# A fused four-layer graph network: whole row stripes, block pairs, and three of four gate products on GpSimd

## The diff under test

A row stripe is loaded by one DMA of 1 MB instead of two of 512 KB; it is issued behind column block 0, once all four blocks of the stripe that held its buffer are used. TensorE takes a stripe as blocks 0 and 1, both last-layer pieces, blocks 2 and 3, and both K products of the stripe before. VectorE takes add 0, the gate multiply of block 3 of the stripe before, add 1, low halves 0 and 1, the degree of the stripe before, adds 2 and 3, low halves 2 and 3. GpSimd multiplies blocks 0, 1 and 2 by the gate, and ScalarE sums all three.

```diff
...
@@ -339,11 +339,10 @@
                              adj[bass.ds(b, 1), q * W:(q + 1) * W, bass.ds(i * P, P)]
                              .rearrange("a (t p) c -> p (a t) c", p=P)).then_inc(col_in[q], 16)
 
-            def row_half(b, i, s, g):
-
-                sp.dma_start(row_slot(s)[:, g * 2 * W:(g + 1) * 2 * W],
-                             adj[bass.ds(b, 1), bass.ds(i * P, P), g * 2 * W:(g + 1) * 2 * W]
-                             .rearrange("a p c -> p (a c)")).then_inc(row_in[s * KP + g], 16)
+            def row_stripe(b, i, s):
+
+                sp.dma_start(row_slot(s), adj[bass.ds(b, 1), bass.ds(i * P, P), :]
+                             .rearrange("a p c -> p (a c)")).then_inc(row_in[s], 16)
 
             def l2_load(b, i):
 
@@ -362,11 +361,11 @@
                 for q in range(Q):
                     sp.wait_ge(turned[q], n + OPEN)
                     col_block(b, i, q)
-                    if q % 2 == 0:
+                    if q == 0:
                         if rows_wait:
-                            for k in (q, q + 1):
-                                sp.wait_ge(row_used[k], n - 1 + OPEN)
-                        row_half(b, i, s, q // 2)
+                            for used in row_used:
+                                sp.wait_ge(used, n - 1 + OPEN)
+                        row_stripe(b, i, s)
 
             for dst, src in ((ident, ident_in), (w1s, w1), (w2s, w2), (wouts, wout), (mask, mask_in)):
                 sp.dma_start(dst[:, :], src).then_inc(consts_in, 16)
@@ -388,8 +387,8 @@
                 sp.dma_start(x0[:, :], x_in[bass.ds(b, 1), :, :].rearrange("a p n -> p (a n)")).then_inc(x_in_done, 16)
                 for q in range(Q):
                     col_block(b, 0, q)
-                    if q % 2 == 0:
-                        row_half(b, 0, 0, q // 2)
+                    if q == 1:
+                        row_stripe(b, 0, 0)
                 sp.wait_ge(proj, b * 2 * EPI + OPEN)
                 sp.wait_ge(u_step, W0_STEP - 1)
                 blocks(b, 1, 1, rows_wait=False)
@@ -621,41 +620,30 @@
                     for q in range(Q):
                         if i > 0 or q > 1:
                             unit(b, i, q)
-                        if q == 0 and i > 1:
-                            k_pair(n - 2, s, 1, first=(i == 2))
-                        elif q in (1, 2) and i + 2 < T:
-                            at_product(i + 2, q - 1)
-                        elif q == Q - 1 and i > 0:
-                            k_pair(n - 1, 1 - s, 0, first=(i == 1))
+                        for k in range(KP):
+                            if q == 1 and i + 2 < T:
+                                at_product(i + 2, k)
+                            elif q == Q - 1 and i > 0:
+                                k_pair(n - 1, 1 - s, k, first=(i == 1))
                     if i == 1:
                         pe.wait_ge(x_lo, b * 4 + OPEN)
                     if i in (1, 2):
                         add_x(i - 1)
 
-            def two_stripes(b, jj, first=False):
-
-                n = b * T + jj * 2
-                if first:
-                    k_pair(n - 2, 0, 0, first=True)
-                for s in range(2):
-                    for q in range(Q):
-                        if not (first and s == 0 and q < 2):
+            def layer_0(b):
+                for k in range(2 * Q):
+                    unit(b, k // Q, k % Q)
+                for k in range(KP):
+                    k_pair(b * T, 0, k, first=True)
+                with pe.Fori(1, TP) as jj:
+                    for s in range(2):
+                        for q in range(Q):
                             unit(b, jj * 2 + s, q)
-                        if q == 0:
-                            k_pair(n + s - 2, s, 1, first=(first and s == 0))
-                        elif q == Q - 1:
-                            k_pair(n + s - 1, 1 - s, 0)
-
-            def layer_0(b):
-                for k in range(2 * Q + 2):
-                    unit(b, k // Q, k % Q)
-                two_stripes(b, 1, first=True)
-                with pe.Fori(2, TP) as jj:
-                    two_stripes(b, jj)
+                        for k in range(KP):
+                            k_pair(b * T + jj * 2 + s - 1, 1 - s, k)
 
             def layers_0_to_2(b, with_y=False):
                 n = b * T
-                k_pair(n + T - 2, 0, 1)
                 if with_y:
                     project_halves(3, b - 1, l3ws)
                 for q in range(KP):
@@ -805,19 +793,23 @@
                 k = k_slot[:, s, q * W:(q + 1) * W]
                 nc.scalar.activation(k, k, ACT.Copy, accum_out=part[:, s, q:q + 1]).then_inc(k_summed, 1)
 
-            def pair_of_stripes(b, jj, last, with_y=False):
+            def pair_of_stripes(b, jj, last, with_y=False, start=False):
 
                 for s in range(2):
                     i = jj * 2 + s
                     head(b, i, 1)
-                    head(b, i, 2)
+                    if not (start and s == 0):
+                        k_sum(b * T + i - 1, 1 - s, 2)
+                    k_sum(b * T + i, s, 0)
                     if with_y:
                         evacuate(b - 1, 3, s)
-                    k_sum(b * T + i, s, 0)
+                    head(b, i, 2)
                     head(b, i, 3)
+                    k_sum(b * T + i, s, 1)
                     if not (last and s == 1):
                         head(b, i + 1, 0)
-                    k_sum(b * T + i, s, 2)
+                    else:
+                        k_sum(b * T + i, s, 2)
 
             def squares(b, e, h):
                 act.wait_ge(e_sum, b * 2 * EPI + 2 * e + h + 1)
...
@@ -1010,30 +1003,37 @@
 
         @block.vector
         def _(dve):
-            def unit(b, jj, s, q, first=False):
-
-                i = jj * 2 + s
-                n = b * T + i
-                dve.wait_ge(row_in[s * KP + q // 2], (b * TP + jj + 1) * 16)
+            def k_add(b, jj, s, q, first=False):
+
+                n = b * T + jj * 2 + s
+                dve.wait_ge(row_in[s], (b * TP + jj + 1) * 16)
                 dve.wait_ge(at_hi[q], n + 1)
                 if first and q == 0:
                     dve.wait_ge(l2_used, b * T - 1 + s + OPEN_L2)
                 dve.wait_ge(k_used[q % KP], n - 1 + OPEN_K)
                 k = k_slot[:, s, q * W:(q + 1) * W]
                 nc.vector.tensor_tensor(k, row_slot(s)[:, q * W:(q + 1) * W], turn[:, q % 2, :], ALU.add).then_inc(row_used[q], 1)
+
+            def low_half(b, jj, s, q):
+
+                i = jj * 2 + s
+                dve.wait_ge(at_hi[q], b * T + i + 1)
                 nc.vector.tensor_tensor(at_q(1, i, q), turn[:, q % 2, :], at_q(0, i, q), ALU.subtract)\
                   .then_inc(at_lo[q], 1)
-                if q % 2:
-                    dve.wait_ge(row_used[q], n + 1 + OPEN)
-                    dve.wait_ge(gated[q], n + 1 + OPEN)
-                    nc.vector.scalar_tensor_tensor(k, k, 1.0, gate[:, 1, :], ALU.mult, ALU.mult,
-                                                   accum_out=part[:, s, q:q + 1]).then_inc(k_done[q], 1)
+
+            def k_last(n, s):
+
+                q = Q - 1
+                k = k_slot[:, s, q * W:(q + 1) * W]
+                dve.wait_ge(row_used[q], n + 1 + OPEN)
+                dve.wait_ge(gated[q], n + 1 + OPEN)
+                nc.vector.scalar_tensor_tensor(k, k, 1.0, gate[:, 1, :], ALU.mult, ALU.mult,
+                                               accum_out=part[:, s, q:q + 1]).then_inc(k_done[q], 1)
 
             def degree(n, s):
 
-                for q in (1, 3):
-                    dve.wait_ge(k_done[q], n + 1 + OPEN)
-                dve.wait_ge(k_summed, (n + 1) * 2)
+                dve.wait_ge(k_done[Q - 1], n + 1 + OPEN)
+                dve.wait_ge(k_summed, (n + 1) * (Q - 1))
                 nc.vector.tensor_reduce(deg[:, s, 0:1], part[:, s, :], AX.X, ALU.add).then_inc(deg_sum, 1)
                 dve.wait_ge(deg_sum, n + 1)
                 nc.vector.tensor_scalar(deg[:, s, 1:2], deg[:, s, 0:1], 0.5, DEG_EPS, ALU.mult, ALU.max)\
@@ -1181,11 +1181,19 @@
 
             def stripe(b, jj, s, first=False, start=False):
 
-                unit(b, jj, s, 0, first=first)
+                n = b * T + jj * 2 + s
+                k_add(b, jj, s, 0, first=first)
                 if not start:
-                    degree(b * T + jj * 2 + s - 1, 1 - s)
-                for q in range(1, Q):
-                    unit(b, jj, s, q)
+                    k_last(n - 1, 1 - s)
+                k_add(b, jj, s, 1)
+                for q in range(2):
+                    low_half(b, jj, s, q)
+                if not start:
+                    degree(n - 1, 1 - s)
+                for q in range(2, Q):
+                    k_add(b, jj, s, q)
+                for q in range(2, Q):
+                    low_half(b, jj, s, q)
 
             def y_sums(b):
 
...
@@ -1406,14 +1415,14 @@
 
         @block.gpsimd
         def _(pool):
```

(25 more changed lines are left out.)

## What the kernel has to compute

```python
# layer 0
Ws = 0.5 * (W + jnp.swapaxes(W, -1, -2))            # W is adj
A = jax.nn.sigmoid(U @ U.T)
K = Ws * A[None, :, :]
deg = jnp.maximum(K.sum(axis=-1), EPS)
d = jax.lax.rsqrt(deg)
K = K * d[:, :, None] * d[:, None, :]
return w_scale * jnp.einsum('bnm,bmc->bnc', K, x)
# layer 1: three times relu(adj @ (h @ W + b)), then h @ Wout + bout
# layer 2: adj @ (x @ weight) + bias
# layer 3
y = jnp.matmul(adj_matrix, x) + x
y = jnp.matmul(y, weight) + bias
y = y / jnp.maximum(norm, 1e-12)
# masked mean and variance over all graphs, affine, relu
# around each layer
x = _layernorm(x + layer(x, adj), axis=-1)
```

## Where the time went without the edit

| what | value |
| --- | --- |
| median time of 3 runs | 2409.74 us (2404.57 to 2414.91) |
| profiled execution | 2399.49 us, span 2397.7 us |
| busy share of the span | PE 91%, DVE 53%, ACT 41%, POOL 25% |
| granted TensorE clock, mean | 0.989 |
| first stage of the first graph, 60 to 80 us: busy of 20 us | PE 16.11, DVE 19.45, ACT 16.75, POOL 10.17; DMA share 1.04, 325 GB/s |
| the same stage, start of a K product on the chain of waits, and of its like two stripes on | 79.95 us, 93.19 us |
| merged stage, 350 to 370 us: busy of 20 us | PE 19.71, DVE 18.96, ACT 16.35, POOL 9.95; DMA share 0.96, 305 GB/s |
| merged stage, 390 to 410 us: busy of 20 us | PE 18.48, DVE 19.12, ACT 16.59, POOL 9.84; DMA share 0.94, 295 GB/s |

### One profiled run, no edit

The page is one execution under the profiler, slowest core; times in us unless marked ns, Lnnn a source line. Parts: engine busy times, 40 slices in busy tenths (PEclk is TensorE's granted clock), DMA queues, the critical chain, the costliest instruction groups (busy, mean ns, idle before and its releaser), DMA issues.

```text
span 2397.7 us, 42332 instructions
## 1 busy us (share of the span) xinstructions
PE 2193.2 (91%) x13024; PEld 1032.3 (43%) x13122; DVE 1263.6 (53%) x2597; ACT 986.8 (41%) x2089; POOL 593.1 (25%) x588
## 2 busy tenths in 40 slices
PE   4889989998999989999899989999898998999986
PEld 2344344443445434453444534444344543445354
DVE  7951189322982159621794119932398125962147
ACT  5831078212761047410682117711276104741036
POOL 2510044200541024300343004420144102430014
PEclk9999999999999999999999999999999999999998
DMA  8920688118970289315891178801896038931531
GB/s 237 321 97 18 251 261 281 42 36 296 299 229 27 105 301 306 131 44 209 265 314 39 44 272 278 276 27 55 285 301 202 28 133 285 306 117 44 210 141 71
DMA packets 337741, 430.59 MB, mean 180 GB/s; under 512 B 17234, under 2 KB 280404, under 8 KB 323156
## 3 DMA queue, kind: packets, MB, share of 16 engines
q1 hardware_dynamic: 335056, 419.79, 52.6%
q10 hardware_dynamic: 2564, 8.92, 1.2%
HBM read 416.58 MB, written 12.06 MB: 179 GB/s over the span
## 4 chain that ended last, share of the span: by engine, by line
PE 74%; DMA 8%; DVE 8%; issue 5%; ACT 3%; POOL 1%; ACTq 0%; DVEq 0%; POOLq 0%; SPq 0%
PE acc L548 13%; PE side L440 9%; PE acc L503 9%; PE acc L505 9%; PE acc L504 9%; PE acc L451 8%; PE acc L566 7%; DMA pair<-adj 4%; DMA col_ring<-adj 3%; PE side L493 2%; PE side L443 2%; DVE at L1024 1%; PE side L473 1%; PE side L458 1%; ACT gate L800 1%
## 5 line engine op out<-in xcount | busy, mean ns | idle before, releaser
L1414 POOL TENSOR_TENSOR pair<-pair,gate 128x512 f32<-128x512 f32 x256 | 326.4, 1275 | 642.4 <-DVE pair L1023 614.5
L548 PE MATMUL acc<-at,xs 128*64 128x512 f16 x3072 | 389.8, 393 | 41.5 <-DVE xs L1132 33.4
L440 PE MATMUL side<-ident,col_ring 128*128 128x128 f32 x2048 | 337.0, 288 | 93.0 <-DVE at L1024 42.2
L503 PE MATMUL acc<-at,pair 128*128 128x512 f16 (+1 forms) x1024 | 388.3, 379 | 0.0
L504 PE MATMUL acc<-at,pair 128*128 128x512 f16 (+1 forms) x1024 | 388.1, 379 | 0.0
L505 PE MATMUL acc<-at,pair 128*128 128x512 f16 (+1 forms) x1024 | 388.1, 379 | 0.0
L797 ACT ACTIVATE at<-side 128x512 f32 (+1 forms) x512 | 306.0, 598 | 192.6 <-PE side L440 165.3
L440 PEld LDWEIGHTS side<-ident,col_ring 128*128 128x128 f32 x2048 | 217.3, 142 | 381.0 <-issue 204.7
L1024 DVE TENSOR_TENSOR at<-side,at 128x512 f32 (+1 forms) x512 | 350.1, 684 | 0.0
L800 ACT ACTIVATE gate<-side 128x512 f32<-128x512 f32 x512 | 305.1, 596 | 0.1
L451 PE MATMUL acc<-pair,v 128*64 128x512 f32 x1024 | 272.4, 616 | 12.8 <-POOL v L1427 6.6
(11 more groups left out here) (172 smaller groups left out, 2160.5 us busy)
## 6 DMA issues: line engine op xcount, KB each, us to landing
col_ring<-adj SPq DMA_DIRECT2D x512, 256.0 KB, 5.0
row_ring<-adj SPq DMA_DIRECT2D x128, 512.0 KB, 5.6
ht<-adj SPq DMA_DIRECT2D x128, 512.0 KB, 5.6
pair<-adj SPq DMA_DIRECT2D x56, 1024.0 KB, 5.9
row_ring<-adj SPq DMA_DIRECT2D x24, 1024.0 KB, 6.1
col_ring<-adj SPq DMA_DIRECT2D x16, 1024.0 KB, 6.3
ht<-adj SPq DMA_DIRECT2D x16, 1024.0 KB, 6.0
xs<-adj SPq DMA_DIRECT2D x16, 512.0 KB, 5.0
```

The costliest lines, as they stand in the source:

```text
L440: mm = nc.tensor.transpose(turn[:, q % 2, t * P:(t + 1) * P], col_ring[:, q, t, :], ident[:, :])
L503: nc.tensor.matmul(out_c, hi, at_q(0, j, c), start=start, stop=False)
L548: mm = nc.tensor.matmul(acc[g * C:(g + 1) * C, home, :], xs[:, i, part_ * C:(part_ + 1) * C], at[:, h, i, c:c + W], start=(first and n == ...
L1414: nc.gpsimd.tensor_tensor(k, k, gate[:, 0, :], ALU.mult).then_inc(k_done[q], 1)
```

## Timing with the edit

The edit cost 7.5% of the run time.

| | time, median | ratio to before |
| --- | --- | --- |
| before | 2407.15 us (2402.89 to 2414.91, 4 runs) | |
| changed | 2588.32 us (2583.76 to 2591.86, 4 runs) | 1.0745 [1.0717, 1.0773] |

The changed kernel is 181 us slower. The profiled executions have spans of 2397.7 and 2581.8 us. The last layer's first product, which follows the first graph's stage, starts at 143.8 us before and at 175.0 us after, so the first graph accounts for 31 us; the other seven take the remaining 153 us, 22 us each.

A forecast was written before the change was run, and what follows sets the result against it. The prediction took TensorE to set the pace, 8.5 instead of 6.8 us a stripe; 161 us for seven graphs and 28 us for the first sum to 189 us over 2410 us, shaded down to 2585 us, range 2480 to 2640.

The forecast's parts named there:

- The late bank: Merged stage: block 0's PSUM bank is free at about 4.1 us, TensorE wants it at 3.1 us: a stall near 1 us.
- What sets the pace: Where the change acts, TensorE sets the pace with 6.8 us a stripe, and VectorE is almost as full.
- The late v: Degree follows low half 1 at 4.5 us, v takes 1.82 us, K products start near 6.5 us, another 0.8 us late.
- having room: GpSimd has room for the one multiply (0.60 us on VectorE) that the change takes from VectorE.
- The size: A stripe takes 8.5 instead of 6.8 us; 23 us for each of seven graphs, 28 us for the first.
- the two K products behind it: End of a stripe on TensorE: two K products of 1.01 us start near 6.5 us and end at 8.5 us.
- the saving by grouping: TensorE's fuller back-to-back pieces and the lighter VectorE save 0.2 us a stripe, counted only in the case for faster.
- the other side: Latencies overlap within a pair, so 0.2 us a stripe and the DMA waits are saved: 2380 us; chance of faster 0.05.
- DMA waits that fade at the slower pace: Merged stage: an estimated 4 us of DMA waits fade, taken off the 27 us lost over 16 stripes.
- One transfer for a row stripe: Row stripe loads: one transfer instead of two changes little.

## Looking back

### Why the prediction was right

**The main cause.** The change is slower because of the order in which the in-order engines take the work of a stripe, not because of the work that it moves. With the 1 MB stripes and GpSimd's third multiply alone in the kernel before, the time was 2426.8 us, 0.8% [0.3, 1.2] above before; with the new orders as well it is 2588.32 us, 7.45% and 181 us above. A stripe takes 8.05 us instead of 6.77, and in it TensorE waits 1.10 us until VectorE, behind an add, the old stripe's multiply and another add, has made block 0's low half and so freed its PSUM bank, and 0.61 us for `v`. The wait for `v` is the one that closes the loop: the chain of waits runs through VectorE's add, two multiplies on GpSimd, `d` and `v` to the K products. The late bank is a second path of nearly the same length: with `v` early and the low halves left late, a stripe still took 7.72 us.

**What sets the pace.** The prediction said that TensorE does, with 6.8 us a stripe. In the merged stage it did: 6.77 us before, and its busy time over the launch did not change (2193.2 and 2190.0 us), while the span grew by 184 us. In the first graph's stage it did not: at 60 to 80 us TensorE was busy for 16.11 of 20 us and VectorE for 19.45. In the changed kernel no engine is full (TensorE 15.07, VectorE 14.67 and GpSimd 13.51 of 20 us at 390 to 410 us); the chain through several engines sets the pace.

**The late bank.** The prediction put block 2 at 4.1 us into the stripe, by adding up VectorE's queue. It came at 4.04 us (390.90 less 386.86), after a wait of 1.10 us where near 1 us was forecast. This step held. What it costs by itself no run shows: with each low half right behind its add and the last multiply first, the changed kernel took 2531.95 us (ratio 1.0512 instead of 1.0745), but that order also made `v` 0.33 us sooner, which is all that the stripe gained.

**The late v.** The prediction had the K products start at 6.5 us because the degree stands behind two low halves and takes 1.82 us from there to the end of `v`. The degree did start at 4.50 us, but the rest took 1.63 us, and the K products started at 6.19 us. The reason given was only half of it: GpSimd's second multiply and the degree end within 0.1 us of each other, and `d` needs both. With the degree early and GpSimd's order left, `v` was still late (a wait of 0.84 us); moving `d` and `v` ahead of the multiplies in that kernel took it from 2537.4 to 2504.61 us. The prediction named GpSimd only as having room. It is busy for 31% of the launch, but for 13.51 of 20 us in the merged stage at 390 to 410 us, and its queue is first in, first out: the 0.56 us of `d` and the 0.29 us of `v` stood behind 2.9 us of multiplies. By the Trainium skill (PSUM — Partial Sum Buffer, section Engine vs sequencer instructions) the queues of ScalarE, VectorE and GpSimd are strictly FIFO; the trace of the kernel with the degree early agrees, with a degree done at 394.52 us and `d` started at 398.53. That the time fits the forecast is in this step partly luck, as the degree and the multiplies happened to tie.

**The size.** Forecast were 8.5 us a stripe, 8.05 were measured. Two terms were too large: the late `v`, by 0.3 us, and the two K products behind it, put at 2.02 us where the eight grouped matmuls take 1.86. The prediction kept the saving by grouping (0.43 us over the whole stripe) only for the other side. It also took off 4 us a graph for DMA waits that fade at the slower pace. No run shows such a saving: TensorE's waits for column blocks were 11.9 us over the whole launch before and 12.6 after. Forecast were 23 us a graph and 28 us for the first; measured were 22 and 31. These totals came out close by luck, because an error ran the other way: beside the regular stripes there are slower ones, some of them at a lower granted clock. 1.28 us over 16 stripes and seven graphs is 143 us, and 153 were lost. In the first graph, where 8.5 us were forecast too, the K products start 7.9 to 8.2 us apart in some stripes and 8.5 to 9.1 in the others, 8.56 in the mean of 14. Eight of the nine long stripes hold K products at a lower clock (up to 3.03 us instead of 1.94); the prediction had no term for the clock.

**Where the other side went.** The strongest case for faster was that the pairs run closer and VectorE is lighter. The pairs do run closer, by 0.43 us a stripe, but alone in the kernel before they took it from 2412.16 to 2468.53 us (2.4% [1.8, 3.0]), as the second bank of a pair comes back later than TensorE wants it. One transfer for a row stripe gained nothing. The Trainium skill (DMA: Bandwidth & Descriptors, section Measured (HBM→SBUF, 128 partitions, SWDGE, issued from GpSimd)) advises batches of 1 MiB and more; the trace agrees in so far as a 1 MB stripe landed 5.1 us after its issue in the median and a 512 KB half 5.6 us, and the packets got fewer (337741 before, 319314 after). But the transfers were not what TensorE waited for, and with the loads alone its waits for column blocks rose from 11.9 to 23.0 us.

**How the parts add up.** They don't. The loads alone cost 0.8%, TensorE's pairs alone 2.4%, everything except the pairs 10.7%, all together 7.45%. An order on one engine is good or bad only with the orders of the others. With low halves and `v` both early the changed kernel still took 2504.61 us, ratio 1.0389. Two causes for this rest are left open. The chain of waits ran through ScalarE's sum of block 0, which waits for GpSimd and stands ahead of the next blocks; that was read from the trace, not tested. And the pairs may cost it by themselves: in the kernel before, with VectorE going block by block as here, they alone made a stripe 7.21 us, against 7.33 here.

### What to carry to other kernels

When engines hand banks to each other in rings, write down for each bank when the last reader is done, by adding up the queue ahead of that reader, and compare it with the time at which the next writer wants it; here that sum met the measured start within 0.1 us. Do it for every path that meets at the engine that sets the pace, and follow the chain of waits to see which one closes the loop. Put what frees a shared bank, and what feeds the engine that sets the pace, ahead of bulk work in each in-order queue, and keep short links of a critical path (here the 0.6 us power and the 0.3 us product) off the tail of long operations, also on an engine that looks idle in the average over the launch. The largest wait in the list is not what its removal brings: taking away 93 us of waits for one thing added 35 us of waits for the next.

### What the runs showed that was not expected

- Like matmuls in longer groups are cheaper: two blocks together start 1.45 us apart from the next work instead of 2 x 0.80, eight K matmuls take 1.86 us instead of 2 x 1.01. Over a stripe that is 0.43 us of 6.77.
- GpSimd's multiply of a 128 x 512 block is slower beside VectorE's gate multiply. The durations (min, median, max in ns) in the changed kernel, and in the one that differs from it only in VectorE's order, last multiply first and low halves early:

```profile
L1423 POOL TENSOR_TENSOR pair<-pair,gate x384: 1259/1280/1663, 28.2 to 2296.8; 128x512 f32<-128x512 f32 x192
...
L1421 POOL TENSOR_TENSOR pair<-pair,gate x384: 1261/1277/1289, 28.0 to 2234.2; 128x512 f32<-128x512 f32 x192
```

  In the changed kernel 120 of the 384 ran while VectorE did its own gate multiply, and took 1653 ns in the mean; the other 264, many of them beside VectorE's adds and low halves, took 1275 ns, as in the kernel before. The same split shows in the changed kernel with TensorE's old order (1651 and 1271 ns). In the other seven kernels, before among them, no two such multiplies overlap and none on GpSimd takes over 1300 ns. VectorE's multiply did not get longer (684 ns); it has both inputs in SBUF, where its adds and low halves read one from PSUM. The 0.38 us lie on the path of `v`, once a stripe; by themselves they would give back little, as the degree is done only at 391.69 us. Why the two multiplies disturb each other was not tested.
- The granted TensorE clock fell in stretches of the changed kernel. In the first graph's stage it was 1.00 at 60 to 80 us before, with 16.11 of 20 us busy, and 0.91 after, with 13.63 busy, so part of that stretch ran at 1.2 instead of 2.4 GHz. There eight K matmuls took 3.03 us:

```profile
67.38 3.03 PE L450 MATMUL acc<-pair,v 128*64 128x512 f32 x8 [0.16 <-POOL v L1436]
```

  At full clock they take 1.94 us, as in the stripe shown above. The Trainium skill (TensorE: Matmul & The Clock Gate, section What's actually happening) describes a gate that halves this clock by how busy TensorE has been; the two traces agree with that direction. The busy time of 20 us is no sure sign, though: with the low halves early the same stretch had 12.71 us busy and a clock of 1.00. What share of the 181 us is the clock's was not measured by itself. An estimate from the mean clocks of the two profiled executions, 0.989 and 0.978: 0.011 of 2398 us and 0.022 of 2582 us are missing, 26 and 57 us, so some 30 us of the loss could be the clock's if TensorE had been busy in all the slow time.
